# Decoder layer with experts: another order of work at three junctions

### Which function is being tuned?

```python
x = x + self_attention(layernorm(x))            # 8 x 256 tokens of 256, 16 heads, 4 key heads, causal
x = x + cross_attention(layernorm(x), ctx)      # 64 context tokens per batch, 16 heads, 8 key heads
n = layernorm(x)
logits = n @ gate_kernel                        # 8 experts
top, which = top_k(logits, 2)                   # weights = softmax(top)
h = silu(n @ w0[e]) * (n @ w1[e])               # 256 -> 512, for the two chosen experts
x = x + sum_k weight_k * (h @ wo[e])            # 512 -> 256
```

### Which lines change?

- On TensorE the end of cross attention is written out: transposes of the last pair's tile 2, scores of tile 3, rank of group GL-2, outputs of tiles 1 and 2, transposes of tile 3, `rt` of GL-1, outputs of tile 3, the gate of GL-1, 8 dummy matmuls (16 before), and the rest of the routing, then 40 dummy matmuls (44 before).
- The other engines follow that order. The last softmax scaling is on VectorE instead of GpSimd. GpSimd scatters the first copy of GL-2 before the power and the store of GL-1.
- At the first junction the two `k` fills come one step earlier, five `vw` fills instead of three come before `xt`, the banks of these fills change, and the mask's bias is computed at `MASK_AT`.
- The DMA queue's engine reads the first two row numbers before it waits for the last scatters. The splits of the first two experts' output weights wait for other things, and come before the first tile.
- TensorE's expert loop is rotated: a turn begins with `finish` of a tile and ends with `begin` (the first half of the hidden products) of the next one.

```diff
-    tail = {cm.last_step - 1: [("k", 0, 0)], cm.last_step: [("k", 0, 1)]}
+    tail = {cm.last_step - 2: [("k", 0, 0)], cm.last_step - 1: [("k", 0, 1)]}
...
-    start = [("v", 0, 0), ("v", 0, 1)] + [("vw", 0, g) for g in range(3)] + \
-            [("xt", 0, c) for c in range(HC)] + [("vw", 0, g) for g in range(3, NG)]
+    start = [("v", 0, 0), ("v", 0, 1)] + [("vw", 0, g) for g in range(5)] + \
+            [("xt", 0, c) for c in range(HC)] + [("vw", 0, g) for g in range(5, NG)]
+    START_BANKS = ("t", "o0", "o1", "y1", "q", "t", "s0", "s1", "o0", "o1", "y1", "s0")
...
+            first_rows = [row_at(None, j) for j in range(2)]
+            sp.wait_ge(scattered[GL], 16 * 2 * GROUPS[GL][1])
...
                     if packs_at(p, t) == GL - 1:
                         ids(GL - 1)
+                        scatter(GL - 2, 0)
                     group_power(packs_at(p, t))
                     store_x(packs_at(p, t))
...
+            last = PAIRS - 1                       # ScalarE
+            exponential(last, 2)
+            for c in range(HC):
+                high(("rt", GL - 2, c))
+            tile_highs(last, 2)
+            high(("gate", GL - 2, 0))
+            pack_again(GL - 2)
+            tile_highs(last, 3)
+            exp_gap(GL - 2)
+            exponential(last, 3)
+            split_hi(0, 1)
+            tile_highs(PAIRS, 0)
+            pack(GL - 1)
+            high(("rt", GL - 1, 0))
+            pack_again(GL - 1)
+            high(("gate", GL - 1, 0))
+            exp_gap(GL - 1)
+            pack_again(GL)
+            high(("rt", GL, 0))
+            high(("gate", GL, 0))
             exp_gap(GL)
             split_hi(*range(2, 2 * (E - 2)))
...
+            split_we_hi(0, 1)
...
+                if (p, t) == (PAIRS - 1, 3):
+                    dve.wait_ge(rinv_ready, q + 1)
+                    pr = prob[:, t % 2, :].rearrange("p (h s) -> p h s", s=S2)
+                    dve.tensor_tensor(pr, pr, rinv[:, t % 2, :].unsqueeze(2).to_broadcast([P, NH, S2]), ALU.mult)\
+                        .then_inc(last_prob_ready, 1)
...
+                    dve.tensor_scalar(bias[:], keep[:], -1.0, -NEG, ALU.add, ALU.mult).then_inc(mask_ready, 1)
...
-            dve.tensor_scalar(bias[:], keep[:], -1.0, -NEG, ALU.add, ALU.mult).then_inc(mask_ready, 1)
...
+            last = PAIRS - 1                       # VectorE
+            softmax_shift(last, 3)
+            place_rows(GL - 2)
+            tile_lows(last, 3)
+            softmax_sum(last, 3)
+            residual(last, 1)
+            group_stats(last, 1)
+            residual(last, 2)
+            group_stats(last, 2)
+            group_shift(GL - 1)
+            tile_lows(PAIRS, 0)
+            residual(last, 3)
+            group_stats(last, 3)
+            pick_two(GL - 1)
             pack(GL)
             place_rows(GL - 1)
             pick_two(GL)
...
-            keep_busy(pe, bank[IT_BANK][:, 0:P], ident[:], 44)
+            last = PAIRS - 1                       # TensorE
+            transposes(last, 2)
+            scores(last, 3)
+            fill(("rank", GL - 2, 0))
+            outputs(last, 1)
+            outputs(last, 2)
+            transposes(last, 3)
+            fill(("rt", GL - 1, 0))
+            outputs(last, 3)
+            fill(("gate", GL - 1, 0))
+            keep_busy(pe, bank[IT_BANK][:, 0:P], ident[:], 8)
+            fill(("rank", GL - 1, 0))
+            fill(("rt", GL, 0))
+            fill(("gate", GL, 0))
+            fill(("rank", GL, 0))
+            fill(("count", GL, 0))
+            keep_busy(pe, bank[IT_BANK][:, 0:P], ident[:], 40)
...
-            all_tiles(pe, run)
+            begin(None, 0)
+            for j in range(PEEL):
+                finish(None, j)
+                begin(None, j + 1)
+            with pe.Fori(0, (TILES - PEEL - UNROLL) // UNROLL) as q:
+                for j in range(PEEL, PEEL + UNROLL):
+                    finish(q, j)
+                    begin(q, j + 1)
+            for j in range(TILES - UNROLL, TILES):
+                finish(None, j)
+                if j < LAST:
+                    begin(None, j + 1)
```

More of the change, by code:

```diff
@@ L787, in cross_and_experts @@
     sum_ready, rinv_ready, prob_ready = sem("sum_ready"), sem("rinv_ready"), sem("prob_ready")
+    last_prob_ready = sem("last_prob_ready")
     y_done = full["y0"]
@@ L902, in cross_and_experts @@
     for i, name in enumerate(start):
-        use_fill(name, ("t", "o0", "o1", "y1", "q", "s0", "s1"), i)
+        use_fill(name, START_BANKS, i)
     for p, t in SLOTS:
@@ L908, in cross_and_experts @@
         if earlier_tile(p, t, 2):
-            order.use("y0", ("y",) + tuple(earlier_tile(p, t, 2)), "")
+            order.use("y1" if (p, t) == (PAIRS, 0) else "y0", ("y",) + tuple(earlier_tile(p, t, 2)), "")
         for i, name in enumerate(early_fills(p, t) + late_fills(p, t) if fills_first(p, t) else
@@ L1005, in _, with row_at @@
                 load_we(e)
-            sp.wait_ge(y_done, NT)
+            sp.wait_ge(y_done, NT - 1)
             sp.wait_ge(x_stored, 16 * GL)
+            for g, (_, n) in enumerate(GROUPS[:GL]):
+                sp.wait_ge(scattered[g], 16 * 2 * n)
             sp.wait_ge(table_ready, 2)
-            for g, (_, n) in enumerate(GROUPS):
-                sp.wait_ge(scattered[g], 16 * 2 * n)
+            def row_at(q, j):
+                return sp.value_load(row_of[0:1, bass.ds(count(q, j), 1)], min_val=0, max_val=EMPTY)
+            first_rows = [row_at(None, j) for j in range(2)]
+            sp.wait_ge(scattered[GL], 16 * 2 * GROUPS[GL][1])
             def load_rows(q, j):
                 wait_added(sp, q, j, 1 - ROWBUFS)
-                at = sp.value_load(row_of[0:1, bass.ds(count(q, j), 1)], min_val=0, max_val=EMPTY)
+                at = first_rows[j] if q is None and j < len(first_rows) else row_at(q, j)
                 sp.dma_start(rows[:, j % ROWBUFS, :], slots[bass.ds(at, P), :]).then_inc(rows_loaded[j % ROWBUFS], 16)
@@ L1118, in _ @@
                         ids(GL - 1)
+                        scatter(GL - 2, 0)
                     group_power(packs_at(p, t))
                     store_x(packs_at(p, t))
-                if p < PAIRS:
+                if p < PAIRS and (p, t) != (PAIRS - 1, 3):
                     pool.wait_ge(rinv_ready, q + 1)
@@ L1127, in _ @@
                     power(p + 1)
-                if places_at(p, t) is not None:
+                if places_at(p, t) is not None and places_at(p, t) < GL - 2:
                     scatter(places_at(p, t), 0)
@@ L1186, in pack @@
                 act.wait_ge(g_shift_ready, g + 1)
[L1187 to L1191, removed]
+                for i in range(n):
+                    act.activation(packed[g][0][:, i, 0:HID], x_all[:, first + i, :], ACT.Identity,
+                                   scale=g_rstd[:, i:i + 1], bias=g_shift[:, i:i + 1]).then_inc(rows_packed, 1)
             def pack_again(g):
@@ L1222, in _, with exponential @@
                 high(name)
[L1223 to L1227, removed]
+            def exponential(p, t):
+                act.wait_ge(shifted, 2 * (p * TT + t + 1))
+                act.activation(prob[:, t % 2, :], prob[:, t % 2, :], ACT.Exp, scale=SCALE).then_inc(exp_done, 1)
+            for p, t in SLOTS[:-4]:
                 early = early_fills(p, t) if fills_first(p, t) else []
@@ L1230, in _ @@
                     high(name)
-                if p < PAIRS:
-                    act.wait_ge(shifted, 2 * (p * TT + t + 1))
-                    act.activation(prob[:, t % 2, :], prob[:, t % 2, :], ACT.Exp, scale=SCALE).then_inc(exp_done, 1)
+                exponential(p, t)
                 if places_at(p, t) is not None:
                     exp_gap(places_at(p, t))
[L1236 to L1252, removed]
+                for name in early[4 if t == 1 else 2:] + late_fills(p, t):
+                    high(name)
+                tile_highs(p, t)
                 if packs_at(p, t) is not None:
                     pack(packs_at(p, t))
-                if (p, t) == (PAIRS, 0):
-                    split_hi(0, 1)
+            last = PAIRS - 1
[18 more added lines that the diff above has]
+            high(("gate", GL, 0))
             exp_gap(GL)
@@ L1262, in split_we_hi @@
                     if e == 0:
+                        act.wait_ge(we_loaded, 16 * (E - 2))
+                        act.wait_ge(scattered[GL - 1], 16 * 2 * GROUPS[GL - 1][1])
+                    if e == 2:
                         act.wait_ge(x_stored, 16 * len(GROUPS))
-                        act.wait_ge(we_loaded, 16 * (E - 2))
                     if e == E - 2:
@@ L1281, in run @@
                 if q is None and j < PEEL:
-                    split_we_hi(*((0, 1), (2, 3), (4,), (5,), (6,), (7,), ())[j])
+                    split_we_hi(*((2,), (3,), (4,), (5,), (6,), (7,), ())[j])
                     if j in (2, 3):
@@ L1534, in _ @@
                 low(name)
[L1535 to L1576, removed]
```

(49 more changed lines are left out.)

### What does the profiler show before the change?

The page is one execution under the profiler, slowest core; times in us unless marked ns, Lnnn a source line. Parts: engine busy times, 40 slices in busy tenths (PEclk is TensorE's granted clock), DMA queues, the critical chain, the costliest instruction groups (busy, mean ns, idle before and its releaser), DMA issues.

```text
span 888.6 us, 16550 instructions
## 1 busy us (share of the span) xinstructions
PE 841.7 (95%) x5545; PEld 740.9 (83%) x5546; DVE 562.0 (63%) x1618; ACT 460.7 (52%) x1226; POOL 292.6 (33%) x413
## 2 busy tenths in 40 slices
PE   7899999999999999999888999999778999999995
PEld 7788888888888988888767889888777888888884
DVE  5667656665565655556468888988767844444442
ACT  4776666666566665666434444463446632232321
POOL 1333323332223322333102131442574952322322
PEclk9999999999999999999999999999989999999998
DMA  9000999000000000003000000014656233332332
GB/s 325 7 2 10 314 314 248 1 1 1 1 1 1 26 1 1 1 1 96 1 25 1 1 24 1 28 46 164 227 191 202 43 57 50 53 54 48 53 54 30
DMA packets 46019, 60.15 MB, mean 68 GB/s; under 512 B 2816, under 2 KB 37760, under 8 KB 45824
## 3 DMA queue, kind: packets, MB, share of 16 engines
q1 hardware_dynamic: 38208, 47.83, 17.6%
q0 software_dynamic: 7744, 11.44, 7.0%
HBM read 30.65 MB, written 28.61 MB: 67 GB/s over the span
## 4 chain that ended last, share of the span: by engine, by line
PE 78%; DVE 10%; ACT 4%; DMA 2%; POOL 2%; issue 2%; POOLq 0%; SPq 0%; ACTq 0%
PE bank_o L47 5%; PE bank_t L495 4%; PE bank_o L48 4%; PE bank_o L49 4%; PE bank_y L47 4%; PE bank_q L47 4%; PE bank_y L48 4%; PE bank_y L49 4%; PE bank_q L48 4%; PE bank_q L49 4%; PE bank_s L47 4%; PE bank_s L48 4%; PE bank_s L49 4%; PE bank_s L487 3%; PE bank_o L41 2%
## 5 line engine op out<-in xcount | busy, mean ns | idle before, releaser
L289 POOL TENSOR_TENSOR a_prob<-a_prob,a_rinv 128x128 f32<-128x128 f32 (+1 forms) x256 | 124.2, 506 | 297.1 <-DVE a_rinv L382 295.0
L357 DVE TENSOR_TENSOR a_pT_lo<-bank_t,a_pT_hi 128x384 fp32r<-128x384 f32 x128 | 70.5, 551 | 101.7 <-ACT a_pT_hi L305 101.7
L305 ACT ACTIVATE a_pT_hi<-bank_t 128x384 fp32r<-128x384 f32 x128 | 62.9, 491 | 105.0 <-PE bank_t L495 105.0
L318 ACT ACTIVATE a_prob<-a_masked,a_negmax 128x128 f32<-128x128 f32 (+1 forms) x256 | 114.9, 461 | 0.0
L1155 POOL DMA_INDIRECT out_dram<-b_y,b_rows x39 | 63.3, 1624 | 114.8 <-DVE b_y L1610 110.5
L415 DVE CUSTOM_DVE_ANT_0 a_masked<-bank_s,a_causal 128x128 f32<-128x128 f32 (+1 forms) x256 | 80.2, 351 | 7.5 <-PE bank_s L49 7.5
L1288 ACT ACTIVATE b_interT_hi<-bank_o 128x512 fp32r<-128x512 f32 x39 | 23.4, 600 | 106.6 <-PE bank_o L1844 106.6
L357 DVE TENSOR_TENSOR a_oT_lo<-bank_o,a_oT_hi 128x512 fp32r<-128x512 f32 x64 | 44.3, 692 | 49.0 <-ACT a_oT_hi L305 49.0
L47 PE MATMUL bank_y<-a_WprojT_hi,a_oT_hi 128*128 128x256 f32 x256 | 72.6, 283 | 0.6 <-DVE a_oT_lo L357 0.6
L48 PE MATMUL bank_y<-a_WprojT_lo,a_oT_hi 128*128 128x256 f32 x256 | 72.2, 282 | 0.0
L49 PE MATMUL bank_y<-a_WprojT_hi,a_oT_lo 128*128 128x256 f32 x256 | 72.2, 282 | 0.0
(11 more groups left out here) (364 smaller groups left out, 2576.6 us busy)
## 6 DMA issues: line engine op xcount, KB each, us to landing
slots<-a_nobody SPq DMA_DIRECT2D x1, 16641.0 KB, 64.2
b_W<-in_L_ffn_w_kernel_dram SPq DMA_DIRECT2D x16, 512.0 KB, 6.6
b_rows<-slots SPq DMA_DIRECT2D x39, 129.0 KB, 2.1
b_We_lo<-in_L_ffn_wo_kernel_dram SPq DMA_DIRECT2D x8, 512.0 KB, 8.3
a_stage<-n_L_attn_weight_qkv_dram SPq DMA_DIRECT2D x5, 512.0 KB, 8.0
x_WqT<-in_L_xattn_Wq_dram SPq DMA_DIRECT2D x1, 2048.0 KB, 8.3
b_wo<-in_L_xattn_Wo_dram SPq DMA_DIRECT2D x1, 2048.0 KB, 8.5
x_WqT<-_L_attn_weight_proj_dram SPq DMA_DIRECT2D x3, 512.0 KB, 11.8
```

What stands on the lines that cost most here:

```text
L289: pool.tensor_tensor(prob[:, u % 3, a:b], prob[:, u % 3, a:b], rinv[:, u % 4, i:i + 1].to_broadcast([P, b - a]), ALU.mult)\
L305: act.activation(dst.hi, src, ACT.Copy).then_inc(half[n], 1)
L318: act.activation(prob[:, u % 3, a:b], masked[:, u % 2, a:b], ACT.Exp, scale=-1.0, bias=negmax[:, u % 4, i:i + 1], accum_out=rowsum[:, u % ...
L357: dve.tensor_tensor(dst.lo, src, dst.hi.bitcast(F32), ALU.subtract).then_inc(free[n], 1)
```

### How fast was the old version?

| | before |
|---|---|
| median of 3 runs | 891.77 us |
| profiled execution: time, span | 890.38 us, 888.6 us |
| TensorE / VectorE / ScalarE / GpSimd busy | 95% / 63% / 52% / 33% |
| granted TensorE clock, mean | 0.988 |
| TensorE busy in 420:480 us | 52.12 of 60 us |
| TensorE busy in 640:650 us, granted clock | 6.85 us, 0.66 |
| TensorE busy in 660:670 us, granted clock | 7.00 us, 0.66 |
| TensorE busy in 740:860 us | 117.38 of 120 us |

### Faster or slower?

About level: a run takes 0.32% less time than it did.

The changed kernel takes 888.97 us (median of 12 runs, 886.12 to 893.78) against 891.81 us (median of 12, 890.01 to 894.97). The ratio is 0.9968 with a 95% interval of 0.9956 to 0.9981: 2.8 us faster, not 11.

What follows compares the result with a forecast made beforehand. The prediction took TensorE (95% busy) to bound the kernel, starved only where stages meet. It summed 3.5 + 4.5 + 1 + 2 = 11 us, so 891.8 - 11 = 880.8 us, range 875.5 to 887.

Steps and rivals of the forecast that it cites:

- forecast at 5.5 us faster: End of cross attention, routing and experts' start: 4.5 us, and 1 us more for early row numbers and weight splits.
- The first junction: End of self attention, 420 to 480 us: k products and mask's bias earlier, about 3.5 us of 7.9 us lost back.
- about 5 us sooner: End of cross attention: two output tiles fill TensorE during tile 3's softmax, so the last output products start about 5 us sooner.
- GpSimd follows: Routing at the end of cross attention: GpSimd's sixteen scatters start some 5 us earlier, so it follows.
- gives about 1 us back: Last routing: gate of the group before behind the last outputs, its choice before the last group's pack; about 1 us back.
- also move with it: Start of the experts: VectorE's six weight splits, 6.90 us behind the tile table, also move earlier.
- the 4.5 us of the forecast: Gain taken for the end of cross attention with last outputs, gate, scatters and splits: 4.5 us.
- early row numbers and weight splits bring 1 us more: Start of the experts: row numbers read before the last wait and expert weights split earlier, 1 us more.
- the forecast's way to the slower side: Two choices in a row, fewer dummies at 0.66 clock hold experts' start; loop turns lengthen 0.5 us: 895 us, slower chance 0.03.
- The loop's 2 us: Expert loop: six long products ahead of each turn may cover part of its 3.8 us in 7 times, 2 us.

### Why was the prediction wrong?

The kernel became 2.8 us faster (ratio 0.9968, 0.9956 to 0.9981) where 11 us were forecast, 880.8 us with a range of 875.5 to 887. **The main cause is that two parts work against each other: the new order where the attentions meet alone makes the kernel 6.7 us faster (ratio 0.9925, 0.9905 to 0.9946), and the new end of cross attention with its routing and the experts' start, forecast at 5.5 us faster, alone makes it 3.7 us slower (ratio 1.0041, 1.0026 to 1.0056).** The rotated expert loop does nothing (0.9995, 0.9979 to 1.0011).

- **The first junction: right, and undersized.** The forecast was 3.5 us, from TensorE's waits for the copied k and v (2.2 and 2.6 us). In the trace they became nothing and 0.9 us, and everything in cross attention runs 3.65 us earlier. Timed alone the part gave 6.7 us, 4.8 to 8.5 us, by the ratio, and 5.1 us by the medians. Where the rest comes from stays open: nine dummy matmuls in the wait for v, put in to hold the clock, made the kernel before 0.19% slower, not faster.
- **The last outputs "about 5 us sooner": this is the first step that failed.** The last output products did start 3.0 us sooner beyond the first junction's lead (645.12 instead of 651.73 us, less 3.65). But eleven of them ran at the half clock behind a wait of 2.93 us for the rows of group GL-1, where those of the kernel before ran at the full clock, so the last add came only 1.9 us sooner (5.53 less 3.65). Against the kernel with only the first junction changed it came 0.9 us sooner (649.35 instead of 650.26), and with the new end alone 0.9 us sooner than in the kernel before (653.97 instead of 654.88). With the outputs put ahead of the transposes of those rows they all ran at the full clock and the last add came at 648.47 us, but VectorE then waited 1.15 us for GL-1's logits and the kernel took 889.6 us (ratio 0.9975), no better than the changed one; with GpSimd's power earlier the 2.93 us became 2.22, and the kernel took 889.4 us (0.9972).
- **GpSimd follows, and the gate behind the outputs "gives about 1 us back": the routing gave back as much as had been won.** From the last add to the complete tile table it was 15.21 us in the trace before and is 17.08 us now, 1.9 us more. GL-1's pick stands between the last add and the last group's pack, from 650.63 to 653.07 us, and the last gate's eight products took 1.86 us where they took 1.04 us, in a stretch with a granted clock of 0.72. Part of this is not the new order's: in the old one the last pack waits for a power that GpSimd computes behind seven scatters, 0.90 us in the trace before but 3.02 us with only the first junction changed, where last add and table are 17.16 us apart. An earlier last add is thus worth little in the old order too, and the table came 3.66 us earlier than before, of which the end of cross attention brought nothing by one pair of traces and 1 us by the other, not the 4.5 us of the forecast. Putting the gate back in front of the last outputs is no cure; it was 2.2 us slower than the changed kernel (ratio 0.9993).
- **The six splits "also move with it", and early row numbers and weight splits bring 1 us more: no.** This is the second failed step. The load of the first rows was issued 4.28 us earlier, 3.66 us of it the table's lead and 0.6 us the early row numbers, and TensorE transposed them at 671.50 instead of 676.36 us. But the experts' start was set by VectorE's six weight splits behind the table, which end before it can make the low part of those rows. The splits took 8.51 instead of 6.90 us, because the output weights' splits, moved ahead, brought GpSimd's subtractions beside them. With those late again the splits took 6.90 us.
- **The clock was named, but only in the forecast's way to the slower side.** Early rows and fewer dummies left TensorE idle for 3.54 us in front of the first hidden products, and the first six of these then started 0.43 instead of 0.23 us apart. They ended 4.35 us after their start, against 3.06 us before. Eight more dummies, nothing else, gave 2.1 us back (ratio 0.9944, 0.9927 to 0.9961), 1.3 us of it on these products in the trace. At the start of the experts the lead shrank from 3.66 to 1.03 us; 1.1 us came back, 0.78 us of it because the first output products no longer waited for GpSimd.
- **The loop's 2 us: no.** The forecast let longer products ahead of the turn cover its 3.8 us in 7 waits. With the loop rotated alone they were 4.5 us in 8, at the next instruction instead. With 3 turns instead of 7 these waits fell to 1.8 us; the kernel's gain of 1.2 us is not clear of the noise, and 1.8 us of waits for loaded rows came in.

The repair follows from this: two of the six splits moved in front of the last add, where VectorE idled for 5.1 us, took the changed kernel to 885.92 us (0.9937). With the old loop and one expert's output weights ahead it took 884.64 us (0.9918), and with 8 tiles a turn 883.46 us (0.9899).

### What carries over to other kernels?

When a change makes an input arrive earlier, ask which engine prepares the other operand and how long it is booked: rows whose load was issued 4.3 us earlier gained nothing beyond the table's lead while VectorE had six splits to do, and moving two of these into idle time was worth 2.8 us. When a piece of a chain is moved forward, look for the other chain that ends beside it: here a last add that came sooner met a power that GpSimd could only compute behind seven scatters. A gap that opens in front of TensorE can cost twice, once as waiting (3.54 us here) and once in the clock of what follows (1.3 us), so the number of dummy matmuls has to be set again after each move of a neighbour. Time each part of a large reordering by itself: here one part alone (ratio 0.9925) was better than the whole (0.9968).

### What did the runs show of the hardware that was not expected?

- VectorE's splits of 128x1024 took 1.15 us each alone (6.90 for six) and 8.51 us for six beside GpSimd's subtractions, and 8.50 to 8.52 us in the six other traces where the same splits ran at once with them. Removing this contention brought nothing by itself (0.9971 against 0.9968) and nothing once the clock was held either (0.9955 against 0.9944).
- The length of a gap alone did not decide the clock. It fell within the first hidden products after 2.15 us of idle time in one trace and stayed up after 1.97 us in another; behind 3.54 us it was already down, and after 1.03 us it stayed up. At the end of cross attention the last output products all ran at the full clock behind a wait of 2.23 us in one trace (outputs ahead of the row transposes) and all at the half clock behind waits of 2.23 and 0.78 us with the gate between them in another. Behind the same wait of 2.6 us for the copied v it stayed at 1.00 in the trace of the kernel before and fell to 0.80 (455:460) in that of the kernel with only the loop rotated, where all that followed ran 1.6 us later.
- A turn of the loop stalled TensorE by 0.5 to 0.6 us on average wherever the turn stood, with short products ahead of it (3.8 us in 7) or with long ones (4.5 us in 8).
- Executions of the same code drift apart early: in eleven traces of kernels that are the same up to there, the second add of self attention came between 446.01 and 449.03 us, all with a granted clock of 1.00 from 420 to 440 us.
- A scatter occupied GpSimd for 0.97 us and the next one started 0.30 us later, so that seven in a row took 8.7 us (644.96 to 653.68 with only the first junction changed).
